# Raw and scaled weights apart, the first stage's tail inside the attention, rows of ones by DMA, and another deal of the second expert products

## The edit

Four edits.

1. The raw weights land in `wqk_raw` and `wv_raw`, a part of `XN_REST` that is free until group 1's q is split, and are scaled from there into `wqk` and `wv`. `shifts` becomes `shift_q` (ahead of the first product) and `shift_v` (behind the first `product_q`). The weights are loaded ahead of the other constants with a semaphore of their own, and `make_xn(0, 0)` moves behind the copy of `bq`.
2. The rows of ones come by four DMAs from the tile `ones` instead of four memsets, and only in the two rows of each half that stay ones.
3. The tail of the first block moves: on SyncE `fill_stack(0, 1)`, the last three stores and the `b1_cols` store into the second block, behind the zeroing of `x_slots`, and `store_q(4)` behind `fill_stack(0, 0)`, which no longer waits for it; on VectorE `split_w(6)` behind the router logits and `split_q(7)`, `split_w(7)` into the routing; on TensorE the five transposes into step 1 of pair 0, and on ScalarE their copies into step 3. `back` and `back_w` are called `split_q` and `split_w` now, with the same body, and like `keep`, `store_q` and `store_w` stand ahead of the first block.
4. `expert_plan` deals the second products of the first two tiles of a pair 1, 2, 2, 2, 1 over five rounds; before, and for the third tile still, 2, 2, 2, 2 over four.

```diff
@@ first block, SyncE
-                const(rw, router_W.rearrange("(c p) e -> p c e", p=P))
-                const(wqk[:, :, :], Wqk_t.rearrange("(c p) n -> p c n", p=P))
-                const(wv[:, :, :], Wv_t.rearrange("(c p) n -> p c n", p=P))
-                for c in range(KC):
-                    const(l1w[:, c:c + 1], ln1_w[c * P:(c + 1) * P].rearrange("(p a) -> p a", a=1))
-                    const(l1b[:, c:c + 1], ln1_b[c * P:(c + 1) * P].rearrange("(p a) -> p a", a=1))
+                weight(wqk_raw, Wqk_t.rearrange("(c p) n -> p c n", p=P))
+                for c in range(KC):
+                    weight(l1w[:, c:c + 1], ln1_w[c * P:(c + 1) * P].rearrange("(p a) -> p a", a=1))
+                weight(wv_raw, Wv_t.rearrange("(c p) n -> p c n", p=P))
+                for c in range(KC):
+                    const(l1b[:, c:c + 1], ln1_b[c * P:(c + 1) * P].rearrange("(p a) -> p a", a=1))
+                const(rw, router_W.rearrange("(c p) e -> p c e", p=P))
...
-                with sp.Fori(1, GROUPS // 2 - 1) as it:
+                def middle(G, par):
+                    keep(G, par)
+                    load_x(G + 2, par)
+                    store_q(G - 1, 1 - par)
+                    store_w(G - 2, par)
+
+                sp.wait_ge(consts_made, 1)
+                for at in (AUX, HALF + AUX):
+                    sp.dma_start(stat_raw[at:at + 2].rearrange("p a (k n) -> p (a k) n", n=P),
+                                 ones[0:2, :].unsqueeze(1).broadcast_to([2, 2 * S // P, P])).then_inc(rows_set, 16)
+                    sp.dma_start(mov_raw[at + 2:at + 4].rearrange("p a (k n) -> p (a k) n", n=P),
+                                 ones[0:2, :].unsqueeze(1).broadcast_to([2, S // P, P])).then_inc(rows_set, 16)
+                with sp.Fori(1, GB // 2) as it:
                     for par in range(2):
-                        G = 2 * it + par
-                        keep(G, par)
-                        load_x(G + 2, par)
-                        store_q(G - 1, 1 - par)
-                        store_w(G - 2, par)
-
-                sp.wait_ge(q_stored[0], 2 * 16 * 3)
-                sp.wait_ge(q_stored[1], 2 * 16 * 2)
+                        middle(2 * it + par, par)
+                middle(GB, 0)
+                keep(GB + 1, 1)
+                load_x(GB + 3, 1)
+                store_w(GB - 1, 1)
+                sp.wait_ge(q_stored[0], 2 * 16 * GB // 2)
+                sp.wait_ge(q_stored[1], 2 * 16 * GB // 2)
...
                 fill_stack(sp, 0, 0)
+                store_q(GB, 0)
                 for G in (GROUPS - 2, GROUPS - 1):
                     keep(G, G % 2)
                     store_q(G - 1, 1 - G % 2)
                     store_w(G - 2, G % 2)
-                fill_stack(sp, 0, 1)
-                store_w(GROUPS - 2, 0)
-                store_q(GROUPS - 1, 1)
-                store_w(GROUPS - 1, 1)
-                sp.wait_ge(b1_copied, 1)
-                sp.dma_start(b1_cols.rearrange("e p c -> p e c"),
-                             b1T.rearrange("p (e c) -> p e c", e=NE)).then_inc(b1_stored, 16)
@@ first block, GpSimd
-                pool.wait_ge(rstd1_ready, 2)
-                for at in (32, 96):
-                    nc.gpsimd.memset(stat_raw[at:at + 32], 1.0)
-                    last = nc.gpsimd.memset(mov_raw[at:at + 32], 1.0)
-                last.then_inc(rows_set, 1)
-                pool.wait_ge(rows_set, 1)
@@ first block, VectorE
-                back_w(GROUPS - 2, 0)
                 nc.vector.reciprocal(rinv, rs_all[:, 1]).then_inc(rinv_step, 1)
...
-                back(GROUPS - 1, 1)
-                back_w(GROUPS - 1, 1)
+                split_w(GROUPS - 2, 0)
@@ first block, ScalarE
+                act.wait_ge(weights_loaded, 16 * N_WEIGHTS)
+                for c in range(KC):
+                    nc.scalar.activation(wqk[:, c], wqk_raw[:, c], ACT.Identity, scale=l1w[:, c:c + 1])
+                    last = nc.scalar.activation(wv[:, c], wv_raw[:, c], ACT.Identity, scale=l1w[:, c:c + 1])
+                last.then_inc(weights_scaled, 1)
                 act.wait_ge(consts_made, 1)
                 act.wait_ge(const_loaded, 16 * N_CONST)
                 for c in range(KC):
                     last = nc.scalar.activation(l1bw[:, c], ones[:, :], ACT.Identity, scale=l1b[:, c:c + 1])
                 last.then_inc(shift_spread, 1)
-                make_xn(0, 0)
                 for k in range(KC):
                     take_turned(0, 0, k)
                 act.wait_ge(shifts_ready, 1)
-                for c in range(KC):
-                    nc.scalar.activation(wqk[:, c], wqk[:, c], ACT.Identity, scale=l1w[:, c:c + 1])
-                    last = nc.scalar.activation(wv[:, c], wv[:, c], ACT.Identity, scale=l1w[:, c:c + 1])
-                last.then_inc(weights_scaled, 1)
-                nc.scalar.copy(bq[:, :], ps[:, 7, 0:KC])
-                nc.scalar.copy(bv[:, :], ps[:, 7, D:2 * D]).then_inc(weights_scaled, 1)
-                act.wait_ge(weights_scaled, 2)
-                group(0, 0)
+                nc.scalar.copy(bq[:, :], ps[:, 7, 0:KC]).then_inc(shifts_taken, 1)
+                make_xn(0, 0)
+                act.wait_ge(shifts_taken, 1)
+                take_q(0, 0)
+                act.wait_ge(shifts_ready, 2)
+                nc.scalar.copy(bv[:, :], ps[:, 7, D:2 * D]).then_inc(shifts_taken, 1)
+                finish(0, 0)          # the rest of group(0, 0)
...
@@ first block, TensorE (shift_q and shift_v are the two halves of shifts, on the raw weights)
-                shifts()
-                pe.wait_ge(weights_scaled, 2)
-                group(0, 0)
+                shift_q()
+                pe.wait_ge(weights_scaled, 1)
+                group(0, 0, first=True)
@@ expert_plan
-                for r in range(4):
-                    rounds[at + 1 + r] += [("h", tt, 2 * r), ("h", tt, 2 * r + 1)]
-                    rounds[at + 2 + r] += [("y", tt, 2 * r), ("y", tt, 2 * r + 1)]
+                for f in range(FC):
+                    rounds[at + 1 + f // 2].append(("h", tt, f))
+                    late = (f + 1) // 2 if tt < 2 else f // 2
+                    rounds[at + 2 + late].append(("y", tt, f))
@@ second block, SyncE, behind the zeroing of x_slots
+                fill_stack(sp, 0, 1)
+                store_w(GROUPS - 2, 0)
+                store_q(GROUPS - 1, 1)
+                store_w(GROUPS - 1, 1)
+                sp.wait_ge(b1_copied, 1)
+                sp.dma_start(b1_cols.rearrange("e p c -> p e c"),
+                             b1T.rearrange("p (e c) -> p e c", e=NE)).then_inc(b1_stored, 16)
@@ second block, ScalarE, pair 0
+                        if route and s == 3:
+                            act.wait_ge(b1_turned, 1)
+                            nc.scalar.copy(wvcT[:, :, :], ps[:, RING + 1].rearrange("p (a b) -> p a b", a=KC))
+                            nc.scalar.copy(b1T, ps[:, RING, 0:NE * FC]).then_inc(b1_copied, 1)
@@ second block, VectorE, routing
                 nc.vector.tensor_tensor(lg, lg, over_experts(mx), ALU.subtract).then_inc(logits_shifted, 1)
+                split_q(GROUPS - 1, 1)
+                split_w(GROUPS - 1, 1)
                 dve.wait_ge(logits_exp, 1)
@@ second block, TensorE, pair 0
+                        if route and s == 1:
+                            pe.wait_ge(turned_loaded, 16 * 2)
+                            nc.tensor.transpose(ps[:, RING, 0:NE * FC], b1row[0:NE * FC], ident[0:NE * FC, 0:NE * FC])
...
+                            last.then_inc(b1_turned, 1)
                         if route and s == 10:
+                            pe.wait_ge(b1_copied, 1)
```

More of the change, by code:

```diff
@@ L170, in build @@
         qp = views(XN_REST)([2, 2, KC, GN])
+        take = views(XN_REST[:, 2 * KC * GN:])
+        wqk_raw = take([KC, D])
+        wv_raw = take([KC, D])
         take = views(early[:, :])
@@ L295, in fill_stack, with keep, store_q @@
                              w.rearrange("d (k r n) -> d r k n", r=2, k=2)[:, r]).then_inc(stack_loaded[hh], 16)
+        def keep(G, par):
+            nc.sync.wait_ge(xn_ready, G + 1)
+            nc.sync.dma_start(XN[:, bass.ds(G * GT, GT), :], xng[:, par]).then_inc(xn_kept[par], 16)
+            nc.sync.dma_start(xn_rows[:, bass.ds(G * GT, GT), :], xng[:, par]).then_inc(xn_kept[par], 16)
+        def store_q(G, par):
+            b, tok = G // GB, (G % GB) * GN
+            nc.sync.wait_ge(q_split, G + 1)
+            for part in range(2):
+                nc.sync.dma_start(q_parts[part, bass.ds(b * D, D), bass.ds(tok, GN)]
+                     .rearrange("(c p) n -> p c n", p=P), qp[:, par, part]).then_inc(q_stored[par], 16)
@@ new lines, in split_w @@
+        def split_w(G, par):
+            rows = slice(0, 64)
+            w = wp[rows, par]
+            nc.vector.wait_ge(w_taken, G + 1)
+            at_least(nc.vector, w_stored[par], 2 * 16 * (G // 2))
+            nc.vector.scalar_tensor_tensor(wr[rows], wf[rows], SPLIT, wf[rows], ALU.mult, ALU.subtract
```

(27 more changed lines are left out.)

82 lines of the change are left out of this document (35 added, 47 removed).

## What the kernel has to compute

```
h   = layernorm(xn) * ln1_w + ln1_b
qk  = h @ Wqk_t ;  v = h @ Wv_t                       # 16 heads of 16 channels
p   = softmax(tau_t * (2 qk.qk - |qk|^2 - |qk|^2) / 4)    # 2048 x 2048 for each of 32 heads
x1  = xn + (p @ v) @ Wo_t * gamma1
attn = x1 + channel_diffusion(layernorm(x1)) * gamma2      # 32 x 32 maps over channels
e   = argmax(softmax(xn @ router_W + router_b))            # one of 8 experts
ffn = gate * (relu(xn @ W1[e] + b1[e]) @ W2[e] + b2[e])
out = x + attn + ffn
```

## Baseline

| | |
|---|---|
| median of three runs | 1478.68 us (1476.77 to 1479.13) |
| the profiled execution | 1478.41 us, of which the span is 1476.7 |
| TensorE busy | 1391.3 us, 94% of the span |
| ScalarE busy | 1064.6 us, 72% |
| VectorE busy | 403.0 us, 27% |
| GpSimd busy | 232.2 us, 16% |
| mean granted clock of TensorE | 0.987 |

### Profiler output for the unedited kernel

How to read it: one execution, slowest core, us unless ns; L and a number is a source line. 1 busy time by engine, 2 the same in 40 slices (tenths; PEclk the granted TensorE clock), 3 DMA queues, 4 the chain that set the end, 5 groups by cost and what they waited for, 6 DMA issues and landing times. The chain is left out here.

```text
span 1476.7 us, 27029 instructions
## 1 busy us (share of the span) xinstructions
PE 1391.3 (94%) x9041; PEld 663.7 (45%) x9041; DVE 403.0 (27%) x1009; ACT 1064.6 (72%) x1183; POOL 232.2 (16%) x314
## 2 busy tenths in 40 slices
PE   6997999999999999999999999999999999999978
PEld 4752222234444444444444444344444444444867
DVE  6872110011111211112111111111121111123977
ACT  4657999987777777777777777777777777775122
POOL 5210730001001000010010100100001001001870
PEclk9998999999999999999999999999999999999989
DMA  4686442724543626345454454353544645532423
GB/s 165 232 239 215 127 89 54 224 37 115 157 112 123 145 85 170 98 110 167 104 163 114 110 155 116 130 127 87 154 122 105 171 104 157 136 133 84 152 89 115
DMA packets 125321, 195.38 MB, mean 132 GB/s; under 512 B 22336, under 2 KB 91648, under 8 KB 121824
## 3 DMA queue, kind: packets, MB, share of 16 engines
q1 hardware_dynamic: 116240, 177.12, 44.0%
q0 software_dynamic: 9040, 17.71, 4.4%
HBM read 154.63 MB, written 35.95 MB: 129 GB/s over the span
## 5 line engine op out<-in xcount | busy, mean ns | idle before, releaser
L939 ACT ACTIVATE shared<-ps 128x1024 f32<-128x1024 f32 x1024 | 980.5, 1024 | 264.8 <-PE ps L1076 263.8
L1091 PE MATMUL ps<-shared,work 128*17 128x512 f32 x4096 | 505.6, 603 | 0.0
L1076 PE MATMUL ps<-mov,stat 52*128 52x512 f32 x2048 | 423.7, 465 | 51.3 <-ACT shared L939 37.4
L1076 PEld LDWEIGHTS ps<-mov,stat 52*128 52x128 f32 x2048 | 167.5, 185 | 428.4 <-ACT shared L939 402.4
L984 DVE TENSOR_SCALAR work<-ps,work 128x128 f32<-128x128 f32 x312 | 109.6, 351 | 587.2 <-PE ps L1134 572.3
L1091 PEld LDWEIGHTS ps<-shared,work 128*17 128x17 f32 x4096 | 90.1, 97 | 220.8 <-issue 199.2
L1134 PE MATMUL ps<-work,XNW 128*128 128x128 f32 x1248 | 180.7, 288 | 0.0
L1134 PEld LDWEIGHTS ps<-work,XNW 128*128 128x128 f32 x1248 | 151.0, 191 | 57.0 <-issue 57.0
L1118 PE MATMUL ps<-XNW,work 128*128 128x256 f32 x624 | 161.8, 382 | 0.0
L788 POOL DMA_DIRECT2D y_slots<-work x39 | 21.9, 562 | 701.2 <-DVE work L976 642.2
L1118 PEld LDWEIGHTS ps<-XNW,work 128*128 128x128 f32 x624 | 106.5, 191 | 12.8 <-issue 4.8
(11 more groups left out here) (170 smaller groups left out, 689.7 us busy)
## 6 DMA issues: line engine op xcount, KB each, us to landing
XNW<-in_L_ffn_W_dram SPq DMA_DIRECT2D x78, 1024.0 KB, 7.1
stat<-q_parts SPq DMA_DIRECT2D x192, 128.0 KB
mov<-q_parts SPq DMA_DIRECT2D x192, 64.0 KB
xg<-in_L_attn_x_dram SPq DMA_DIRECT2D x16, 512.0 KB, 4.9
q_parts<-XNW SPq DMA_DIRECT2D x16, 512.0 KB, 5.8
x_slots<-work SPq DMA_DIRECT2D x1, 4992.0 KB, 16.4
early<-x_slots SPq DMA_DIRECT2D x39, 128.0 KB, 2.2
early<-in_L_ffn_b_dram SPq DMA_DIRECT2D x39, 128.0 KB, 8.1
```

Source lines behind the costliest of these rows:

```text
L939: nc.scalar.activation(probs[:, s % DEEP, half * 1024:(half + 1) * 1024], ps[:, 2 * half:2 * half + 2].rearrange("p a b -> p (a b)"), ACT. ...
L1076: last = nc.tensor.matmul(ps[:, 2 * half + r], stat[rows, hh, m * P:(m + 1) * P], mov[rows, hh, half * 512:(half + 1) * 512], start=True, ...
L1091: last = nc.tensor.matmul(ps[32 * j:32 * j + VW, AV], Vh[:, hh, m], probs[:, s % DEEP, j * 512:(j + 1) * 512], start=(m == 0), stop=(m == ...
```

## On the chip

New time over old: 0.9847, so faster.

The changed kernel takes 1454.17 us (median of 4 runs, 1452.68 to 1458.67), the kernel before beside it 1478.26 (4 runs, 1476.77 to 1479.13): ratio 0.9847, 95% interval 0.9833 to 0.986. A ratio in this text is an estimate over all runs, so that it is not exactly the quotient of the two medians. The forecast was 1457.0, range 1452.5 to 1463.0. The profiled execution of the changed kernel, the shortest of the four, took 1452.68 us with a span of 1451.0, so the spans of the two profiles differ by 1476.7 - 1451.0 = 25.7 us.

The account below looks back on a forecast made before the run. TensorE sets the pace, stopped by late z at the start, SyncE's issues at the block's end and a 4.80 us round floor. 4.5 + 9.7 - 0.3 - 0.5 + 8.3 = 21.7 us gained: 1457.0, range 1452.5 to 1463.

Parts of the forecast that it names:

- The start: First stage: first product at 14.0, group 1's transposes at 20.3 instead of 25.11; gain 4.8 us, between 2.6 and 6.5.
- The rows of ones: First stage: four DMAs for these rows in SyncE's queue take back 0.3 us, between nothing and 3.8.
- three signs of being wrong: x of group 2 or 4 stops TensorE; `late_loaded` ends VectorE's longest wait before `turn_o(0, 0)`; h2 y1 over 5 us.
- The end of the first block: End of first stage: SyncE's issues moved behind the barrier, block ends at 107.7 instead of 117.39; gain 9.7 us.
- The start of attention and the late constants: Start of attention: net loss 0.3 us from added work, plus 0.5 (0 to 5) from late constants at step 16.
- The count that came out even: Pair 0, late constants: VectorE done 37.2 us after attention's start, needed for `turn_o(0, 0)` at 37.3.
- Rival (a): Behind the zeroing: late constants hold up VectorE by 4 us more; 1461 us, chance 0.12.
- The rounds: Expert pairs: rounds 2 and 7 fall by 0.32 each, 6 and 11 stay at floor 4.80; 13 x 0.64 = 8.3 us.
- rival (b): Expert rounds: the deal gains nothing, rounds 6 and 11 rise by the 0.32 that 2 and 7 lose; 1465, chance 0.11.
- (c): First stage: start and barrier give half, 7 us less; 1464 us, chance 0.09.
- (e): End of first block: no change, if something other than SyncE's issues ended the block; chance 0.02.
- (d): Pair 0: slower, second stack arrives so late behind the zeroing that step 16 stops; up to 1596 us, chance 0.02.

## Looking back

### Why the prediction was right, step by step

**The start.** The step held: 5.71 us in the profile where it said 4.8. But part of the 0.9 on top is luck. In the ten profiles with this start group 1 begins at 19.40 to 20.68, a gain of 4.4 to 5.7, by the length of the first product (5.24 to 6.48 us), and the changed kernel's profile is the earliest of them. The 5.26 that the forecast kept for this product stands at the short end. ScalarE was not near the limit (15.2 in the forecast, whose terms make 15.1): its table load now stands at 0.90, the scalings at 7.96 to 9.66, so TensorE's shift products set the first product at 13.46, and `shift_v` at 1.03 was right. The memsets and the old order, each put back alone, show both edits to be needed.

**The rows of ones.** This term was mis-sized: 0.3 was forecast and 0.9 lost, and with it the first of the prediction's three signs of being wrong came true, since the x of group 4 stopped TensorE. The step said that four issues cost 1.8 us "which SyncE has, since it waits there for `make_xn`"; they cost 3.1, and the wait was shorter than that. It also took the rows' data to be out of the way of the load of x; they were not, as the longer load shows. The rule of the Trainium skill on two-partition transfers (page "DMA: Bandwidth & Descriptors", section "Rules for kernel authors") gave the upper end there, and the trace agrees with it: 1.8 of 16 engines busy, for 3.8 us where the forecast had 5.1. Issued ahead of group 0's keep, the same transfers made no x late enough to stop TensorE, in three profiles of three.

**The end of the first block.** 9.81 against 9.7. The experiment with the second stack put back has SyncE's issues end the block, and gives 4.20 of it back in the wait between the blocks.

**The start of attention and the late constants.** Together 0.58 lost, 0.8 forecast. Up to the ranking products of step 10 nothing is lost: they come 24.49 us behind the first logits before and 24.53 after, where the forecast had 0.3. How the clock credit of 1.0 and the 1.3 of added work share in that the runs don't part; the granted clock was to be 1.00 there, and fell behind the small stops of 0.93, 1.03 and 0.32 us too. The count that came out even was right to a microsecond, though not as it was worked: issued at 33 to 34 and landed 3.6 later makes 36.6 to 37.6 and not 35.9, and VectorE would have been late by 0.6 to 1.6. The last issue ended 33.4 us after the start and VectorE went on at 35.8, so that the issue was right, the landing faster than 3.6, and the constants stopped TensorE for 0.45 (forecast 0.5). Rival (a) had the right mechanism, and with it the second sign of being wrong came true: VectorE waited 3.10 us, but nearly all of it was slack.

**The rounds.** 0.64 a pair, exactly as worked out, and rounds 6 and 11 stay at the floor: rival (b) falls. The old deal put back gives the 0.64 back, and moving one h shows the same rule with 0.60. Rivals (c) and (e) fall with the 4.80 and 9.81 measured, (d) with the 0.45; its 1596 needs the landing of 3.6 us on top of the 169, without which it is 1592.

**The half-clock stretches.** The forecast allowed 2 us either way and put none into the sum; the profile had two instead of four, 3.3 us, and this is most of the 25.7 - 21.7 = 4.0 us by which the profiled execution, the shortest of four, beat it. Nothing shows that to be the change's work, other profiles with the changed deal have three to five: this part is luck. Medians differ by 1478.26 - 1454.17 = 24.1.

### What to carry to other kernels

Where two engines exchange work in rounds, look for the stop inside a light round before counting instructions: work moved into it is free, work moved out of a full round is gained, and three units in nearly every round gave another 1.30 us a pair, twice what this change's deal gave. Do not refine the mixture beyond that: splitting a block of one shape cost TensorE 0.1 to 0.3 us each time here. Read a queue's issue time as work on the path whenever a wait, a barrier or a load stands behind it, and place DMAs that nobody needs soon where the queue is idle.

### What the runs showed of the hardware

The fall of the clock is not priced by the stop in front of it: 4.64 us of waiting at group 1 cost another 5 us of slow products (25.04 to 37.27 where 19.40 to 26.59 does at full clock), and a stop of 1.94 us at group 4 another 3.2. Stops of 0.75 us (changed kernel) and 1.46 us (second stack put back) at the same place cost nothing more, while one of 0.67 us, with the old deal, was followed by products of 7.23 us in place of 5.55.

One DMA of 4992 KB in 1 KB pieces holds the queue that issued it: the next three DMAs took 12.40 us to issue where three of the same take 1.26 us without it, as they did where the zeroing stood last in the queue.

DMAs of two partitions ran on about two engines: 0.11 of 16 were busy while four of them alone moved 96 KB, which took 3.8 us (8.92 to 12.75), and a load of x that overlapped the end of such rows took 4.25 us for its pieces instead of 3.30.
